# Softmax shift on VectorE: one operation with two SBUF inputs after the last max pass, or a max and a scalar operation behind the next slot's first two passes

**Trace summary.** How to read it: one execution, slowest core, us unless ns; L and a number is a source line. 1 busy time by engine, 2 the same in 40 slices (tenths; PEclk the granted TensorE clock), 3 DMA queues, 4 the chain that set the end, 5 groups by cost and what they waited for, 6 DMA issues and landing times.

```text
span 664.5 us, 19469 instructions
## 1 busy us (share of the span) xinstructions
PE 606.8 (91%) x6544; PEld 442.4 (67%) x6544; DVE 596.4 (90%) x1572; ACT 466.1 (70%) x571; POOL 467.1 (70%) x294
## 2 busy tenths in 40 slices
PE   6497899999999999999999999999999999999983
PEld 4263567777667776767766677666776677767782
DVE  5477999999999999999999999999999999999961
ACT  4255777777777778777777777877777777787761
POOL 1012677787777887778777788777877778877761
PEclk9799999999999999999999999999999999999987
DMA  8906599999999999999999999999999999999662
GB/s 182 225 5 117 85 180 160 182 175 177 178 176 170 169 180 177 176 168 170 178 176 177 169 170 180 177 175 169 170 178 177 176 170 169 180 177 179 120 124 43
DMA packets 283970, 107.73 MB, mean 162 GB/s; under 512 B 266544, under 2 KB 275504, under 8 KB 283440
## 3 DMA queue, kind: packets, MB, share of 16 engines
q1 hardware_dynamic: 275168, 73.94, 59.6%
q0 software_dynamic: 8784, 33.56, 31.9%
HBM read 69.73 MB, written 2.10 MB: 108 GB/s over the span
## 4 chain that ended last, share of the span: by engine, by line
PE 58%; DVE 22%; issue 13%; DMA 4%; DVEq 2%; ACT 1%; SPq 0%; POOL 0%; POOLq 0%; ACTq 0%
PE ps L655 14%; PE ps L639 14%; DVE rows L479 14%; PE ps L640 12%; PE ps L656 7%; PE ps L649 5%; DMA k_split<-p_lo 2%; PE ps L735 2%; DVE maxes L479 1%; DVE p_lo L492 1%; PE ps L727 1%; DMA x_rows<-in_x_dram 1%; PE ps L691 1%; DMA dt_parts<-d_parts 1%; PE ps L692 1%
## 5 line engine op out<-in xcount | busy, mean ns | idle before, releaser
L479 DVE CUSTOM_DVE_ANT_0 rows<-ps,mask 128x512 f32<-128x512 f32 x512 | 338.3, 682 | 26.2 <-PE ps L640 24.4
L369 ACT ACTIVATE rows<-rows,shift,exp_scale 128x2048 f32<-128x2048 f32 x128 | 268.4, 2097 | 0.9 <-DVE shift L486 0.9
L292 POOL TENSOR_TENSOR d_parts<-rows,d_parts 128x2048 f16<-128x2048 f32 x64 | 261.9, 4092 | 1.7
L639 PE MATMUL ps<-k_split,q_hi 128*128 128x512 f16 x512 | 196.9, 385 | 33.3 <-DVE maxes L479 19.7
L375 ACT CAST p_hi<-ps 128x1024 f16<-128x1024 f32 x128 | 128.5, 1004 | 122.9 <-PE ps L649 122.9
L287 POOL CAST d_parts<-rows 128x2048 f16<-128x2048 f32 x64 | 120.9, 1889 | 117.0 <-ACT rows L369 117.0
L640 PE MATMUL ps<-k_split,q_lo 128*128 128x512 f16 x512 | 195.1, 381 | 0.0
L492 DVE TENSOR_TENSOR p_lo<-ps,p_hi 128x1024 f16<-128x1024 f32 x128 | 155.3, 1213 | 1.7 <-ACT p_hi L375 1.6
L649 PE MATMUL ps<-ident,rows 128*128 128x128 f32 x1024 | 135.8, 277 | 6.0 <-DVE q_lo L572 3.4
L649 PEld LDWEIGHTS ps<-ident,rows 128*128 128x128 f32 x1024 | 119.0, 142 | 25.3 <-DVE q_lo L572 4.3
L639 PEld LDWEIGHTS ps<-k_split,q_hi 128*128 (+1 forms) x512 | 49.9, 98 | 96.8 <-DVE maxes L479 69.3
(11 more groups left out here) (65 smaller groups left out, 489.7 us busy)
## 6 DMA issues: line engine op xcount, KB each, us to landing
x_cols<-in_adj_dram POOLq DMA_DIRECT2D x58, 512.0 KB, 6.4
mask<-in_adj_dram POOLq DMA_DIRECT2D x3, 1024.0 KB, 8.2
x_rows<-in_x_dram SPq DMA_DIRECT2D x4, 512.0 KB, 5.8
out_dram<-normed SPq DMA_DIRECT2D x32, 64.0 KB, 5.8
dt_parts<-d_parts SPq DMA_TRANSPOSE x64, 8.6
k_split<-p_hi SPq DMA_DIRECT2D x4, 128.0 KB, 8.9
k_split<-p_lo SPq DMA_DIRECT2D x4, 128.0 KB, 9.6
k_split<-p_hi SPq DMA_DIRECT2D x1, 512.0 KB, 10.2
```

The costliest lines, as they stand in the source:

```text
L292: nc.gpsimd.tensor_tensor(d_parts[:, h, 1, :], rows[:, h, SEND_COLS], d_parts[:, h, 0, :], ALU.subtract)\
L369: nc.scalar.activation(rows[:, h, c], rows[:, h, c], ACT.Exp, bias=shift[:, h:h + 1], scale=exp_scale[:, :], accum_out=sums[:, par, h, par ...
L479: nc.vector.tensor_tensor_reduce(out=rows[:, h, c], in0=ps[:, SCORE + j % 2, :], in1=mask[:, tile_par, c], scale=1.0, scalar=2 * MASKED, o ...
L639: nc.tensor.matmul(ps[:, SCORE + j % 2, :], q_hi[:, h, tile_cols], k_split[:, h, c], start=True, stop=False)
```

**Old kernel.**

| what | value |
|---|---|
| time, median of 3 runs | 665.99 us (664.35 to 666.15) |
| the profiled execution's own time | 666.51 us |
| its span | 664.5 us |
| PE matmul busy | 606.8 us (91%) |
| DVE busy | 596.4 us (90%) |
| ACT busy | 466.1 us (70%) |
| POOL busy | 467.1 us (70%) |
| granted TensorE clock, mean | 0.98 |

**Reference program.**

```python
q = (x @ Wq).reshape(N, HEADS, DH); k = (x @ Wk).reshape(N, HEADS, DH); v = (x @ Wv).reshape(N, HEADS, DV)
scores = jnp.einsum('nhd,mhd->hnm', q * SCALE, k)
scores = jnp.where(adj[None, :, :] > 0, scores, NEG_INF)
attn = jax.nn.softmax(scores, axis=-1)
sat = jnp.einsum('hnm,mhd->nhd', attn, v).reshape(N, V_DIM)
out = jnp.concatenate([sat[:SIZE_U] @ weightr, sat[SIZE_U:] @ weightd], axis=0) + bias
x = _layernorm(x + jax.nn.leaky_relu(out, negative_slope=0.01), axis=-1)
```

**Modification.**

`shift_of` was one two-input reduction over 8 maxima and a constant vector `lifts`, placed behind the eighth max pass. It becomes two operations: `top_of` takes the maximum of the 8 values behind the next slot's first max pass, and `shift_of` multiplies it by a scalar and adds LIFT behind the second. `mask_half`, `leaky` and `offset_of` move from ahead of the first (or behind the second) max pass to behind the new `shift_of`; `invert_sums` stays behind the first pass. The set-up of `lifts` (a memset and one tensor_scalar) and its counts go.

```diff
--- before.py
+++ after.py
@@ -76,8 +75,7 @@
 
         adj_land = x_cols[:, :].bitcast(BF16).rearrange("p (s k) -> p s k", k=HALF)
         maxes = sb("maxes", [P, HEADS, CH], F32)
-        lifts = sb("lifts", [P, CH], F32)
-        lifted = sb("lifted", [P, CH], F32)
+        top = sb("top", [P, HEADS], F32)
         shift = sb("shift", [P, HEADS], F32)
         sums = sb("sums", [P, 2, HEADS, 2], F32)
         total = sb("total", [P, 2, HEADS], F32)
@@ -480,12 +479,16 @@
                                                scale=1.0, scalar=2 * MASKED, op0=ALU.add, op1=ALU.max,
                                                accum_out=maxes[:, h, j:j + 1]).then_inc(scores_taken, 1)
 
+            def top_of(unit, h):
+
+                wait_apart(dve, scores_taken, CH * (unit + 1))
+                nc.vector.tensor_reduce(top[:, h:h + 1], maxes[:, h, :], AX.X, ALU.max).then_inc(tops_ready, 1)
+
             def shift_of(unit, h):
 
-                wait_apart(dve, scores_taken, CH * (unit + 1))
-                nc.vector.tensor_tensor_reduce(out=lifted[:, :], in0=maxes[:, h, :], in1=lifts[:, :],
-                                               scale=neg_scale[:, :], scalar=FARTHEST, op0=ALU.add, op1=ALU.min,
-                                               accum_out=shift[:, h:h + 1]).then_inc(shifts_ready, 1)
+                dve.wait_ge(tops_ready, unit + 1)
+                nc.vector.tensor_scalar(shift[:, h:h + 1], top[:, h:h + 1], neg_scale[:, :], LIFT, ALU.mult, ALU.add)\
+                  .then_inc(shifts_ready, 1)
 
             def lower_turn(n, s):
                 dve.wait_ge(hi_ready, n + 1)
@@ -548,8 +550,6 @@
             nc.vector.tensor_scalar(factors[:, :], recip2[:, :], LIMIT, None, ALU.mult).then_inc(setup, 1)
             nc.vector.tensor_tensor(qk_pow2[:, :], pow2[:, 0:1], pow2[:, 1:2], ALU.mult).then_inc(setup, 1)
             dve.wait_ge(setup, 7)
-            nc.vector.tensor_scalar(lifts[:, :], lifts[:, :], recip2[:, 0:1], recip2[:, 1:2], ALU.mult, ALU.mult)\
-              .then_inc(setup, 1)
             nc.vector.tensor_scalar(exp_scale[:, :], qk_pow2[:, :], SCALE / LIMIT ** 2, None, ALU.mult).then_inc(setup, 1)
             nc.vector.tensor_scalar(neg_scale[:, :], qk_pow2[:, :], -SCALE / LIMIT ** 2, None, ALU.mult)\
               .then_inc(setup, 1)
@@ -579,8 +579,9 @@
                     h, j = divmod(n, CH)
                     mask_max(n, h, 0, 0, j, None)
                     if n == CH:
+                        top_of(0, 0)
+                    elif n == CH + 1:
                         shift_of(0, 0)
-            shift_of(1, 1)
 
             def pair(p, first, last):
                 for k, h, r, unit, tile, end in slots(p, last):
@@ -590,17 +591,21 @@
                         if not end:
                             mask_max(g + j, h, tile + 1, 1 - r, j, unit)
 
+                    take(0)
+                    if not (last and k == 3):
+                        top_of(unit + 1, 1 - h)
+                    if h == 1:
+                        invert_sums(tile, r)
+                    take(1)
+                    if not (last and k == 3):
+                        shift_of(unit + 1, 1 - h)
                     if h == 1 and not last:
                         mask_half(tile + 2, r, 0)
                     elif h == 0 and not (first and r == 0) and not (last and r == 1):
                         mask_half(tile + 1, 1 - r, 1)
                     if h == 0 and not first:
                         leaky(tile - 2)
-                    take(0)
-                    if h == 1:
-                        invert_sums(tile, r)
-                    take(1)
-                    if h == 1 and not first:
+                    elif h == 1 and not first:
                         offset_of(tile - 2, r)
                     take(2)
                     take(3)
@@ -616,8 +621,6 @@
                     if h == 0 and not first:
                         add_eps(tile - 2, r)
                     take(7)
-                    if not end:
-                        shift_of(unit + 2, h)
 
             pair(0, True, False)
             pair(1, False, False)
```

More of the change, by code:

```diff
@@ L26 @@
 WARM_BANKS = 6
-FARTHEST = 3.0e38
 FIRST_TILES = 3
@@ L133, in gnn_layer @@
         scores_taken = sem("scores_taken")
+        tops_ready = sem("tops_ready")
         shifts_ready = sem("shifts_ready")
@@ L159, in gnn_layer @@
         stored = [sem(f"stored{i}") for i in range(2)]
-        SETUP_STEPS = 11
+        SETUP_STEPS = 10
         carrier = {name: sem(f"carrier_{name}") for name in ("DVE", "Pool", "SP")}
@@ L318, in _ @@
             nc.gpsimd.memset(power[:, :], -0.5).then_inc(power_ready, 1)
-            pool.wait_ge(peaks_ready, X_LOADS + 3)
+            pool.wait_ge(peaks_ready, X_LOADS + 2)
             nc.gpsimd.partition_all_reduce(peaks_all[:, :], peaks[:, :], P, bass.bass_isa.ReduceOp.max)\
@@ L522, in offset_of @@
                                         ALU.mult, ALU.mult).then_inc(offset_ready, 1)
-            nc.vector.memset(lifts[:, :], -LIFT * LIMIT ** 2 / SCALE).then_inc(peaks_ready, 1)
             nc.vector.memset(peaks[:, 7:8], 0.0).then_inc(peaks_ready, 1)
```

**Estimate beforehand.** PE and DVE were taken to bound the kernel together; DVE's saving of about 0.6 us a slot would let PE set the slot, regaining 0.27 us x 62 slots = 17 us, for 649 us, range 641 to 660.

**Outcome.** The kernel now needs 5.8% more time.

The changed kernel takes 704.28 us (median of 4 runs, 702.66 to 705.81) against 666.07 us of the kernel before beside it. The ratio is 1.0575, with a 95% interval from 1.0539 to 1.0610: 38 us slower.

The account below looks back on a forecast made before the run.

Parts of the forecast that it names:

- PE and DVE bound the kernel together: Steady part: PE busy 95.4% and DVE 96.2% at full clock, two slots taking 18.44 us with 8.82 us PE work each.
- the change takes 0.81 us out of DVE's gap between the slots: Between a slot's last max pass and the next slot's first: 0.19 us wait plus 0.62 us shift would go.
- the two new operations cost about 0.2 us: On DVE, the two tiny added operations were estimated at 0.2 us a slot, with their waits long fulfilled.
- DVE's need falls from 9.2 to about 8.6 us a slot: DVE saves about 0.6 us a slot and drops under PE's 8.82 us, so PE sets the slot.
- the late exponentials would be taken up by the slack of ACT and POOL: Shift some 0.8 us later delays exponentials; ACT busy 6.91 and POOL 7.30 of 9.22 us should absorb it.
- The expected 17 us of gain: Two thirds of PE's 0.40 us idle ahead of score matmuls returns: 0.27 us x 62 slots; ceiling 25 us.
- The other side that was named: Late exponentials hold up PE and DMA transposes, losing 0.1 us a slot: 672 us; chance of any slowdown 0.06.

**Why the prediction was wrong.**

The prediction was 649 us, range 641 to 660, faster with a chance of 0.89; measured were 704.3 us, 38 us slower.

**The main cause.** The change put the softmax shift, in DVE's order, behind the reciprocal of the row sums, and it made DVE reach that reciprocal before POOL had added the sums, which POOL does only after its 4.09 us subtraction. DVE stops there 1.14 us in the mean in every second slot, the shift and the exponential come late, and POOL's next work hangs on the exponential. Two slots take 19.71 us instead of 18.44; the 1.27 us more, times 31, are 39 us. With the reciprocal alone moved behind the shift the kernel took 673.3 us, so this accounts for 31 of the 38 us. With `offset_of` (a step of the layer normalisation), which waits for POOL in the same way, moved behind the fourth max pass together with the reciprocal, it took 665.9 us, the time before within 0.2%. The rest of the loss was this second stop.

**That PE and DVE bound the kernel together.** Their busy shares were read rightly (95.4% and 96.2%). But part of DVE's busy time was no work: the old two-input shift of 0.62 us in the mean was held until POOL's subtraction ended. In all 44 slots from 200 to 600 us its accumulator was read 0.02 to 0.04 us before that end, whether it had begun 0.23 or 0.77 us before it. POOL, with a busy share of only 78%, took part in setting the slot.

**That the change takes 0.81 us out of DVE's gap between the slots** (0.19 us of wait and 0.62 us of shift) and costs nothing in waits. This is the step that failed, in two ways. The 0.62 us were in part a wait for POOL, and removing the operation does not remove what it waited for: with the two new operations in the old place the mask was held in turn, and the kernel took 663.8 us, a gain of only 0.4%. And nothing was put down for the operations that stand ahead of the shift in the new order: DVE reached the reciprocal earlier than POOL's sum, and stopped there.

**That the two new operations cost about 0.2 us, "their waits long fulfilled".** True of those two: 0.16 and 0.21 us in the records, which overlap with their neighbours (0.08 and 0.13 us from their start to the next start), without idle time. What was not looked at is what stands between them. The reciprocal had been waited for in none of the steady slots, because the held shift kept DVE back until POOL's subtraction ended, and the mask and the first max pass, 1.2 us, stood between that end and it.

**That DVE's need falls from 9.2 to about 8.6 us a slot, under PE's 8.82 us, so that PE sets the slot.** The 9.2 us was the length of the slot; DVE's busy time was 8.88 us. With both stops removed DVE was busy 8.43 of 9.20 us, so it did fall below PE's, and the time was still the one before. DVE's free time alone did not give PE its idle time back.

**That the late exponentials would be taken up by the slack of ACT and POOL.** Partly wrong. The shift did come later even with both stops removed: ACT then still waited 47.8 us for it in 400 us, and PE's idle time stayed (17.7 us, against 17.5 before), more than half of it now ahead of the weighting, in part for the copy of the projection that ACT does behind the exponentials. The expected 17 us of gain never appeared. That the late exponentials make this remainder was read from the trace, not tested by a run. Nor is a limit by the DMA engines tested, whose busy share was 1.00 in these 400 us both before and with the stops removed; PE's matmuls waited only 0.2 us for a DMA transpose there.

**The other side that was named.** A late exponential that holds up transposes, 672 us, was the right direction by a wrong path: what held was mainly the reciprocal's input, and the loss was 0.64 us a slot (half of 1.27) instead of the assumed 0.1. The DMA engines show no part in this loss: their busy share fell from 0.99 to 0.92.

**Moving the mask** behind the second pass looked like a possible cost of the change, but protected it: there the mask was never held (0.68 to 0.69 us in all 41 slots). Put back ahead of the first pass it was held by the subtraction for 3.17 us in the mean, and the kernel took 783.2 us.

**What to carry to other kernels.**

Before an operation is taken off a busy engine, look at when it ends, not only how long it is. If its end falls on another engine's end in every round, and its duration varies (here 277 to 799 ns for the same eight numbers), suspect a wait: taking it out can uncover the next thing that waits for the same event. When a step that starts the next round moves later in an in-order engine, list everything that it now stands behind, and ask of each what it needs from other engines once the engine arrives earlier than it used to. Put operations with inputs from a slow engine behind the one that feeds that engine; here moving the reciprocal behind the shift was worth 31 us.

**What the runs showed of the hardware.**

A VectorE operation can be held by a GpSimd operation without any semaphore. The mask, one bf16 input and 2048 elements a partition, took 0.68 to 0.70 us by itself, 1.25 us when it started 0.70 us before the end of POOL's subtraction, and 3.22 us when it started 2.66 us before it. Each time it ended 0.55 or 0.56 us after that end, wherever it had started; in the kernel with the mask ahead of the first pass all 36 masks between 200 and 600 us did so within 0.55 to 0.57 us. The two small new operations, the maximum of 8 values and the scalar operation on one, were not held: with them in the old place they took 0.16 and 0.21 us in each of 44 slots, although POOL was subtracting when they ran, but for one case. The Trainium skill, page "VectorE: DVE Perf Modes", section "Rules for kernel authors", gives dense bf16 from SBUF to SBUF the fastest mode; here it passes 2048 elements in 0.60 us from start to start, where a max pass takes 0.61 us for 512, which agrees. The max passes, with one input in PSUM and one in SBUF, stayed at 0.66 to 0.69 us while POOL subtracted, and so did not take part; POOL's subtraction itself kept its 4.09 us in all of this. The hold appears in the records sometimes as a longer operation, sometimes, in 11 of 44 slots with the two new operations in the old place, as 0.42 to 0.44 us of idle time that no wait in the profile explains and that ends with POOL's subtraction.
